# Score tiles of the last cross attention: three buffers, scores two tiles ahead, for the last token group

## The chip, the cores and the metric

The kernel runs on one core of a Trainium2 chip. The metric is the device time of one launch in microseconds (us). Before the change it is 2673.2 us, the median of 3 runs (2672.94 to 2674.19). The engines are TensorE (PE in the rows; PEld are its weight loads), VectorE (DVE), ScalarE (ACT), GpSimd (POOL) and SyncE (SP, which issues the DMAs). Each engine works through its own instructions strictly in the order in which they were written, and semaphores make it wait for the others.

## The reference

The input is 8 sequences of 256 tokens with 128 features, and a context of 64 vectors for each. Four blocks follow one another: a gated attention to the context, a second attention to the context, a decoder of 6 layers, and a last attention with a layer normalization. The change concerns the end of the decoder and the last block, so this is what must be computed there, cut to that:

```python
def step(t, p):                                   # 6 decoder layers
    tn = _ln(t, norm_g, norm_b)
    t = _mha(tn, tn, skv, sq, sow, sob, tgt_mask) + t     # self attention, 16 heads of 64
    tn = _ln(t, norm_g, norm_b)
    t = _mha(src, tn, ckv, cq, cow, cob, src_mask) + t    # cross attention to 64 context vectors
    tn = _ln(t, pg, pb)
    t = t + (jax.nn.relu(tn @ w1 + b1) @ w2 + b2)         # feed-forward, 512 wide
    return (t, None)
# last block, for each sequence
w = softmax(q @ k.T / sqrt(128), axis=tokens)     # over the tokens, not over the context
x = w @ v + t
out = (x - mean(x)) * rsqrt(var(x) + 1e-6) * gamma + beta
```

## The kernel before

The 2048 tokens are 4 groups of 512 (g = 0 to 3), a group is 4 tiles of 128 tokens (i = 0 to 3). Everything is float32, kept in SBUF; the scores of the self and the cross attention are made from a high and a low part of each operand with three matmuls.

**The plan.** `schedule()` writes one list of steps, `plan`, each a name with its place, such as `("cs", l, g, i)` with layer l. Each engine's program walks this list and issues its own part of each step. So the list is the order on every engine. The main loop lays down the units of the self attention of all layers and groups. Between them `tick()` takes the next steps of chains that run in the background. A chain `cross(l, g, gap)` is started once group g's self attention in layer l has been laid down (`beside_units`, L385 to L386). It holds what comes after: the second layer normalization (`ln_a` to `ln_d`), the cross attention's tiles, the third layer normalization, the feed-forward (`ff1`, `ff2`) and then the next layer's first normalization or, after the last layer, `last_block` (`lb_a` to `lb_h`). When the units are used up, `back.drain()` (L457) takes one step of each remaining chain in turn. At that time two chains are left: that of group 2, in its last tiles, and all of group 3's.

**One cross tile** (128 tokens against 64 context vectors, 16 heads, so 128 x 1024 scores) is made in these steps:

- `cs`: PE multiplies into two PSUM banks, three matmuls each (L657 to L659). DVE adds the mask while it moves each half into an SBUF buffer (L1394), and takes the maxima (L1396).
- `cd`: POOL subtracts the maxima in the buffer (L1676). `ce`: ACT takes the exponential (L1143).
- `cn`: DVE sums (L1408) and takes reciprocals (L1410), POOL multiplies the buffer by them (L1681).
- `ct`: PE transposes the buffer in 8 pieces (L806), ACT copies them to `cpt` (L1148, two copies).
- `co`: PE multiplies `cpt` with the folded values (L821), DVE adds the result to the tokens `t` (L1431).

The buffer is `cP_of(l, g, i)`: `cwork` for nearly all tiles. For the last layer's last group, even tiles have `cwork` and odd ones `pt[:, 1]`. `cs` waits on DVE until the tile that last held its buffer has been transposed; which tile that is, `tile_before` says.

The function `tiles` (L239 to L260) puts the steps of a group's four tiles on a grid: with a distance `gap` of up to 4 ticks between tiles, `cs` and `cd` of a tile stand at 0, `ce` at 1, `cn` at 2, `ct` at 4 and `co` at 5. The last group has a gap of 2, all others of the six layers 6.

**The last block** of a group: `lb_a` projects keys and values (L1007, L1008) and transposes the finished tokens (L1013), which ACT copies (L1239); `lb_b` is the query projection (PE L1020, ACT L1243); `lb_c` the scores (PE L1029), their maximum (DVE L1589) and the exponential (ACT L1247); `lb_d` scales the values (DVE L1597, L1599); `lb_e` multiplies (PE L1044); `lb_f` adds to the tokens (DVE L1608) and begins the statistics; `lb_g` ends them (DVE, ACT L1154 and L1156, POOL L1686 to L1694); `lb_h` normalizes (DVE L1619, L1622, L1624) and stores (SP).

A group's feed-forward is PE L989 and ACT L1234 for `ff1`, PE L998 and DVE L1576 for `ff2`. The subtraction of the mean in a layer normalization, `ln_c`, is DVE L1467; its statistics and square roots are the same lines as in `lb_g`.

PSUM banks are taken in turn from eight; a step that takes one waits until its former content has been read.

Of the kernel before, what the change touches and what calls it, by code (L numbers as in the profile page):

```python
# [19 lines left out]
NLAYER, NH, HD, FF = 6, 16, 64, 512  # L20
# [3 lines left out]
NG, GT = 4, 4  # L24
# [142 lines left out]
def schedule():  # L167
# [3 lines left out]
    back = Background()  # L171
    ln, stat = Slots(2), Slots(3)

    def add(*step):
        plan.append(step)
# [5 lines left out]
    def layer_norm(l, r, g):  # L181
        while ln.full() or stat.full():
            yield []
        j, before = ln.take(*(("pe_ff1", l, g, 3) if r == 2 else ("pool_tn", l, r, g)))
        x, _ = stat.take()
        yield [("ln_a", l, r, g, x)]
        yield [("ln_b", l, r, g, x)]
        yield [("ln_n", l, r, g, x)]
        stat.done(x)
        yield [("ln_c", l, r, g, x, j, before)]  # L190
        yield []
        if r != 2:
            ln.done(j)
        yield [("ln_d", l, r, g, j)]
        return j

    def feed_forward(l, g, j):
        yield []
        yield [("ff1", l, g, 0, j), ("ff1", l, g, 1, j)]
        yield []  # L200
        ln.done(j)
        yield [("ff1", l, g, 2, j), ("ff1", l, g, 3, j)]
        yield []
        yield [("ff2", l, g)] + ([("ld_ff", l + 1)] if g == NG - 1 and l + 1 < NLAYER else [])

    def first_and_second(g, j):
        while stat.full():
            yield []
        x, _ = stat.take()
        yield [("h_a", g, x, j)]  # L210
        yield [("h_b", g, x, j)]
        stat.done(x)
        yield [("h_c", g, x, j)]
        ln.done(j)
        yield [("h_d", g, j)]
        yield []
        for piece in "abcdefgh":
            yield [("q1_" + piece, g)]
        if g == NG - 1:
            yield [("ld_ff", 0)]  # L220
        yield from layer_norm(0, 0, g)
# [17 lines left out]
    def tiles(l, g, gap):  # L239

        at = dict(cs=0, cd=0, ce=1, cn=2, ct=5, co=7) if gap > 4 else dict(cs=0, cd=0, ce=1, cn=2, ct=4, co=5)
        hj = None
        for tick in range(gap * (GT - 1) + at["co"] + 1):
            steps = []
            for step in ("ct", "co", "cs", "cd", "ce", "cn"):
                i, rest = divmod(tick - at[step], gap)
                if rest == 0 and 0 <= i < GT:
                    if step == "cd" and l < 0:
                        continue
                    if step == "co" and l < 0:  # L250
                        if i == 0:
                            while ln.full():
                                yield steps
                                steps = []
                            hj = ln.take("dve_hd", g, 3)
                        steps.append(("co", l, g, i, *hj))
                    else:
                        steps.append((step, l, g, i))
            yield steps
        return hj  # L260

    def beside(one, other):

        one, other = iter(one), iter(other)
        while True:
            a, b = next(one, None), next(other, None)
            if a is None and b is None:
                return
            yield (a or []) + (b or [])

    def folded(l, g):
        for half in range(2):
            yield [("cm", l, g, half)]
            yield []

    def cross(l, g, gap):
        if l >= 0:
            yield from beside(layer_norm(l, 1, g), [[]] + list(folded(l, g)))
        else:
            yield [("ck", g)]  # L280
            yield []
        yield [("vt", l, g, 0)]
        yield []
        yield [("vt", l, g, 1)]
        hj = yield from tiles(l, g, gap)
        if l < 0:
            yield from first_and_second(g, hj[0])
            return
        j = yield from layer_norm(l, 2, g)
        yield from feed_forward(l, g, j)  # L290
        if l + 1 < NLAYER:
            yield from layer_norm(l + 1, 0, g)
        else:
            yield from last_block(g)
# [18 lines left out]
    def pieces(*chain):  # L313
        return iter([[piece] for piece in chain])
# [18 lines left out]
    def joined(*chains):  # L333
        for chain in chains:
            yield from chain

    def gate_chain():
# [12 lines left out]
        k=pieces(("begin",), ("k0",), ("wm",), ("kh",), ("ck", 0)),  # L350
# [6 lines left out]
        g=joined(pieces(("cg", 0, j0)), (piece for piece in first_and_second(0, j0) if piece)),  # L357
# [9 lines left out]
    def where(k):  # L367
        return k // 64, k // 16 % NG, k % 64
# [6 lines left out]
    def v(slot, half, n):  # L375
        add("v", slot // NG, slot % NG, half, n)
# [4 lines left out]
    def beside_units(k):  # L381

        slot, s = k // 16, k % 16
        l, g, u = where(k)
        if s == 3 and slot:  # L385
            back.start(cross(*where(k - 16)[:2], 6 if slot < NLAYER * NG else 2))  # L386
        if k >= total:
            return
        if 3 <= s < 3 + 4:
            v(slot, 1, s - 3)  # L390
        if 11 <= s < 11 + 4 and slot + 1 < NLAYER * NG:
            v(slot + 1, 0, s - 11)
        if g == NG - 1 and l + 1 < NLAYER:
            if s == 0:
                add("ld_self", l + 1, 0)
            if s == 10:
                add("ld_self", l + 1, 1)
            if s in (2, 9):
                add("wv", l + 1, s // 9)
            if s in (7, 13):  # L400
                add("sw", l + 1, s // 13)
            if s == 12:
                add("ld_wo", l + 1, 0)
        if g == 0:
            if s == 4 and l:
                add("ld_wo", l, 1)
            if s == (12 if l == 0 else 3):
                add("ld_cross", l)
            if s == (13 if l == 0 else 9):
                back.start(cross_weights(l))  # L410
            if s == 10 and l == 0:
                back.start(cross(-1, 3, 4))

    for k in range(0, total + 4, 2):
        more, some = k < total, 2 <= k < total + 2
        l, _, u = where(k)
# [57 lines left out]
def decoder_kernel(nc, A, out):  # L474
# [3 lines left out]
    with ExitStack() as ctx:  # L478
# [26 lines left out]
        work = sb("work", [128, 4, 1024])  # L505
        pt = sb("pt", [128, 2, 1024])
        cwork = sb("cwork", [128, 1024])
# [82 lines left out]
            return NT * (l + 1) + GT * g + i  # L590

        def cP_of(l, g, i):
            if (l, g) in ((-1, 0), (-1, 1)):
                return (cwork[:, :], pt[:, 1, :], work[:, 3, :])[(GT * g + i) % 3]
            return pt[:, 1, :] if two_tiles(l, g) and i % 2 else cwork[:, :]

        def two_tiles(l, g):

            return (l, g) == (NLAYER - 1, NG - 1)

        def tile_before(X, l, g, i):

            if (l, g) in ((-1, 0), (-1, 1)):
                return X - 3
            return X - 2 if two_tiles(l, g) and i else X - 1

        def heads(x):
            return x.rearrange("p (h k) -> p h k", h=NH)
# [1342 lines left out]
```

## Time and profile before

| what | value |
|---|---|
| time, median of 3 runs | 2673.2 us (2672.94 to 2674.19) |
| the profiled execution's own time | 2673.76 us |
| its span, first to last instruction | 2671.8 us |
| PE busy | 2522.2 us (94%) |
| DVE, ACT, POOL busy | 2200.9 (82%), 1918.6 (72%), 1503.3 us (56%) |
| mean granted TensorE clock | 0.981 of full |
| chain that ended last | PE 61%, DVE 29%, POOL 5%, ACT 3%, issue 2% |
| slice 39 of 40, slice 40 of 40: PE busy | 7 tenths, 6 tenths |

A row of the timeline says when an instruction began, how long it or a run of like ones took, the engine and the line, output and inputs, and in brackets how long the engine had been idle and which engine's instruction released it. The chain of waits follows the last instruction back to what released it, and so on. In the windows view PEclk is the granted clock as a share of full speed. A PE that has work all the time is bound by nothing else; where it is idle, the bracket tells for whom it waited.

### The profile page before, as it was taken

To read this page: it belongs to the slowest core of one execution; us is meant where nothing else is said; L and a number is where in the kernel's file an instruction comes from. 1 tells how busy PE (TensorE), PEld (TensorE's weight loads), DVE (VectorE), ACT (ScalarE), POOL (GpSimd) and SP (SyncE) were. 2 spreads that over 40 slices of the span, in tenths; PEclk is the share of its full clock that TensorE was granted. 3 is DMA by queue.
4 is the path that set the end of the run, shared out by engine and by line. 5 is a ranking of instruction groups with operands and counts; after the bars stand their busy time and mean duration, and the time that the engine had idled before them with its cause. 6 is when DMAs were issued, how large, how long until landed. Compare 5 with 4: busy or idle time off the path is not lost.

```text
span 2671.8 us, 55351 instructions
## 1 busy us (share of the span) xinstructions
PE 2522.2 (94%) x20284; PEld 2027.1 (76%) x20284; DVE 2200.9 (82%) x6466; ACT 1918.6 (72%) x5162; POOL 1503.3 (56%) x1573
## 2 busy tenths in 40 slices
PE   7688899999999999999999999999999999999976
PEld 4477687787787787787787787778788778777754
DVE  6787787888888888888888888888888887888873
ACT  4466676877777777777787777787777877776742
POOL 4564555665555565565665565665565565564542
PEclk8899899999999999999999999999999999999987
DMA  3000000000000000000000000000000000000000
GB/s 107 4 13 25 1 26 1 9 26 9 10 18 1 12 23 9 10 18 1 13 22 9 10 18 1 13 22 9 10 18 1 13 22 17 11 1 5 1 5 8
DMA packets 20893, 37.32 MB, mean 14 GB/s; under 512 B 2257, under 2 KB 9297, under 8 KB 20625
## 3 DMA queue, kind: packets, MB, share of 16 engines
q1 hardware_dynamic: 20624, 33.79, 3.8%
q8 instruction: 163, 2.67, 0.4%
q14 instruction: 106, 0.86, 0.1%
HBM read 32.74 MB, written 1.05 MB: 13 GB/s over the span
## 4 chain that ended last, share of the span: by engine, by line
PE 61%; DVE 29%; POOL 5%; ACT 3%; issue 2%; DMA 0%; SPq 0%; POOLq 0%
PE ps L951 8%; PE ps L920 8%; DVE work L1551 8%; PE ps L932 8%; DVE lnbuf L1467 6%; PE ps L821 5%; PE ps L657 5%; PE ps L659 5%; PE ps L658 4%; PE ps L965 4%; PE ps L806 3%; PE ps L998 3%; PE ps L989 3%; DVE qk_lo L1530 2%; DVE C_lo L1364 2%; POOL work L1740 2%
## 5 line engine op out<-in xcount | busy, mean ns | idle before, releaser
L1740 POOL TENSOR_TENSOR work<-work,rden 128x512 f32<-128x512 f32 x768 | 784.4, 1043 | 290.8 <-DVE rden L1557 290.6
L1213 ACT ACTIVATE work<-work,nmx 128x256 f32<-128x256 f32 x1536 | 761.9, 500 | 145.9 <-DVE nmx L1551 145.4
L1551 DVE CUSTOM_DVE_ANT_0 work<-ps,maskb,rowscale 128x256 f32<-128x256 f32 x1536 | 634.7, 478 | 63.6 <-PE ps L920 62.8
L1676 POOL TENSOR_TENSOR cwork<-cwork,cmx 128x1024 f32<-128x1024 f32 x94 | 178.9, 1903 | 431.5 <-DVE cmx L1396 431.5
L932 PE MATMUL ps<-ident,work 128*128 128x128 f32 x3072 | 406.6, 277 | 4.8 <-DVE Vp L1378 3.0
L932 PEld LDWEIGHTS ps<-ident,work 128*128 128x128 f32 x3072 | 344.8, 141 | 85.2 <-issue 65.3
L951 PE MATMUL ps<-pt,V 128*64 128x256 f32 x3072 | 376.1, 387 | 1.2 <-DVE qk_lo L1530 1.0
L1681 POOL TENSOR_TENSOR cwork<-cwork,crec 128x1024 f32<-128x1024 f32 x105 | 199.9, 1904 | 228.9 <-DVE crec L1410 228.8
L1199 ACT CAST qk_hi<-ps 128x512 fp32r<-128x512 f32 x384 | 219.9, 590 | 146.3 <-PE ps L659 133.7
L1561 DVE COPY pt<-ps 128x512 f32<-128x512 f32 x384 | 257.4, 676 | 73.4 <-PE ps L932 67.1
L1213 ACT ACTIVATION_READ_ACCUMULATOR work<-work,nmx 128x1 f32 x1536 | 291.0, 189 | 0.0
L951 PEld LDWEIGHTS ps<-pt,V 128*64 128x64 f32 x3072 | 204.5, 137 | 111.5 <-issue 2.0
L1530 DVE TENSOR_TENSOR qk_lo<-ps,qk_hi 128x512 fp32r<-128x512 f32 x384 | 250.1, 678 | 29.9 <-ACT qk_hi L1199 29.8
L920 PE MATMUL ps<-qk_hi 64*128 64x256 f32 x1536 | 244.9, 310 | 13.3 <-DVE qk_lo L1530 8.8
L1219 ACT COPY pt<-ps 128x512 f32<-128x512 f32 x384 | 223.6, 582 | 45.9 <-PE ps L932 45.3
L821 PEld LDWEIGHTS ps<-Vp,cpt 128*128 128x128 f32 x1792 | 221.3, 196 | 13.3 <-issue 3.6
L821 PE MATMUL ps<-Vp,cpt 128*128 128x128 f32 x1792 | 224.9, 280 | 2.9 <-ACT cpt L1148 2.7
L920 PE MATMUL ps<-qk_lo,qk_hi 64*128 64x256 f32 x1536 | 221.5, 279 | 0.0
L920 PE MATMUL ps<-qk_hi,qk_lo 64*128 64x256 f32 x1536 | 221.0, 278 | 0.0
L965 PE MATMUL ps<-wo,oT 128*128 128x128 f32 x1536 | 206.2, 277 | 0.9 <-ACT oT L1223 0.9
L920 PEld LDWEIGHTS ps<-qk_hi 64*128 64x128 f32 x1536 | 149.9, 185 | 74.7 <-issue 54.9
L1467 DVE TENSOR_SCALAR lnbuf<-t,mv 128x128 f32<-128x128 f32 x288 | 179.5, 684 | 27.0 <-POOL mv L1694 27.0
(220 smaller groups left out, 5146.1 us busy)
## 6 DMA issues: line engine op xcount, KB each, us to landing
wo<-in_wo SPq DMA_DIRECT2D x12, 256.0 KB, 2.6
stage<-in_cqT SPq DMA_DIRECT2D x6, 512.0 KB, 3.2
stage<-in_co SPq DMA_DIRECT2D x6, 512.0 KB, 3.2
w<-in_w SPq DMA_DIRECT2D x12, 256.0 KB, 2.8
stage<-in_wv SPq DMA_DIRECT2D x5, 512.0 KB, 5.2
stage<-in_wq SPq DMA_DIRECT2D x10, 256.0 KB, 3.6
stage<-in_wk SPq DMA_DIRECT2D x10, 256.0 KB, 3.3
G<-in_mask SPq DMA_DIRECT2D x8, 256.0 KB, 3.2
```

The source lines that it names most:

```text
L821: m = pe.matmul(ps, cpt[:, 128 * hp:128 * hp + 128], Vp[:, i // 2, hp, :], start=hp == 0, stop=hp == NHP - 1)
L920: m = pe.matmul(pair[h][:, 256 * a:256 * a + 256], ql[p, hp % 2, 0, q], kl[p, hp % 2, 1, k], start=i == 0, stop=i == 2)
L932: m = pe.transpose(ps[:, 256 * kt + 128 * a:256 * kt + 128 * a + 128], P4[:, a, h, 128 * kt:128 * kt + 128], ident[:, :])
L951: m = pe.matmul(ps[64 * h:64 * h + 64, SEQ * b:SEQ * b + SEQ], V[:, 2 * b + kt, e], T[:, 512 * h + 256 * kt:512 * h + 256 * kt + 256], sta ...
L965: m = pe.matmul(ps[:, c], oT[:, c], wo[:, hp, :], start=hp == 0 and a == 0, stop=hp == NHP - 1 and a == GT - 1)
L1213: e = act.activation(P4[:, a, h, :], P4[:, a, h, :], ACT.Exp, bias=nmx[:, x, c:c + 1], scale=-1.0, accum_out=den[:, x, c:c + 1])
L1219: act.copy(T_of(l, u)[:, 0:512], banks.at("tu", l, u, 0)[:, :]).then_inc(up("act_tu", l, u), 1)
L1467: k = dve.tensor_scalar(lnbuf[:, j, 128 * c:128 * c + 128], t[:, GT * g + c, :], mv[:, x, c, 0:1], mv[:, x, c, 1:2], ALU.subtract, ALU.mult)
L1530: dve.tensor_tensor(qk_lo[:, hp % 2, i, :], ps[:, :], f(qk_hi[:, hp % 2, i, :]), ALU.subtract).then_inc(up("dve_qk", l, g, hp, i), 1)
L1551: k = dve.tensor_tensor_reduce(P4[:, a, h, :], ps[:, 256 * a:256 * a + 256], maskb[:, n, :], rowscale[:, n:n + 1], BIG, ALU.add, ALU.min, ...
L1561: dve.tensor_copy(T_of(l, u)[:, 512:1024], banks.at("tu", l, u, 1)[:, :]).then_inc(up("dve_tu", l, u), 1)
L1740: pool.tensor_tensor(P4[:, a, :, :], P4[:, a, :, :], r, ALU.mult).then_inc(up("pool_nm", l, u, a), 1)
```

## The change

For the last layer's last group a function `last_tiles` replaces the grid of `tiles`: in each round it issues `cs` and `cd` of tile i, then `ce` and `cn` of tile i - 1, then `ct` and `co` of tile i - 2. `ce` now stands behind the next tile's `cs`, and a tile's turns (`ct`) behind the scores of two later tiles. There are three buffers: `cwork`, `work[:, 0]` and `work[:, 1]`, used as i modulo 3, so that tiles 0, 1 and 2 wait for the last tile of group 2 and tile 3 for tile 0. `two_tiles` is gone. The last argument of `cross` is 6 for every group in `beside_units`; for the last group it is not used any more, and for the others it was 6 before.

```diff
--- before.py
+++ after.py
@@ -259,6 +259,18 @@
             yield steps
         return hj
 
+    def last_tiles():
+
+        l, g = NLAYER - 1, NG - 1
+        for i in range(GT + 2):
+            if i < GT:
+                yield [("cs", l, g, i), ("cd", l, g, i)]
+            if 1 <= i <= GT:
+                yield [("ce", l, g, i - 1), ("cn", l, g, i - 1)]
+            if i >= 2:
+                yield [("ct", l, g, i - 2)]
+                yield [("co", l, g, i - 2)]
+
     def beside(one, other):
 
         one, other = iter(one), iter(other)
@@ -282,7 +294,10 @@
         yield [("vt", l, g, 0)]
         yield []
         yield [("vt", l, g, 1)]
-        hj = yield from tiles(l, g, gap)
+        if (l, g) == (NLAYER - 1, NG - 1):
+            yield from last_tiles()
+        else:
+            hj = yield from tiles(l, g, gap)
         if l < 0:
             yield from first_and_second(g, hj[0])
             return
@@ -383,7 +398,7 @@
         slot, s = k // 16, k % 16
         l, g, u = where(k)
         if s == 3 and slot:
-            back.start(cross(*where(k - 16)[:2], 6 if slot < NLAYER * NG else 2))
+            back.start(cross(*where(k - 16)[:2], 6))
         if k >= total:
             return
         if 3 <= s < 3 + 4:
@@ -590,19 +605,14 @@
             return NT * (l + 1) + GT * g + i
 
         def cP_of(l, g, i):
+
             if (l, g) in ((-1, 0), (-1, 1)):
                 return (cwork[:, :], pt[:, 1, :], work[:, 3, :])[(GT * g + i) % 3]
-            return pt[:, 1, :] if two_tiles(l, g) and i % 2 else cwork[:, :]
-
-        def two_tiles(l, g):
-
-            return (l, g) == (NLAYER - 1, NG - 1)
+            return (cwork[:, :], work[:, 0, :], work[:, 1, :])[i % 3] if (l, g) == (NLAYER - 1, NG - 1) else cwork[:, :]
 
         def tile_before(X, l, g, i):
 
-            if (l, g) in ((-1, 0), (-1, 1)):
-                return X - 3
-            return X - 2 if two_tiles(l, g) and i else X - 1
+            return X - 3 if (l, g) in ((-1, 0), (-1, 1)) or (l, g) == (NLAYER - 1, NG - 1) and i == 3 else X - 1 - i * ((l, g) == (NLAYER - 1, NG - 1))
 
         def heads(x):
             return x.rearrange("p (h k) -> p h k", h=NH)
```

The order of steps is the same up to `ff1` of group 2 behind the first scores of group 3. Three places show what moves. On PE, from the end of group 2's `ff1` on (scores are L657 to L659, `ff2` L998, turns L806, `co` L821; ten lines further down in the changed file), before:

```order
L806 MATMUL ps6<-ident,cwork 128x128 x4
L806 MATMUL ps1<-ident,cwork 128x128 x4
L657 MATMUL ps4<-C_hi,tn_hi 128x512
L658 MATMUL ps4<-C_lo,tn_hi 128x512
L659 MATMUL ps4<-C_hi,tn_lo 128x512
L657 MATMUL ps7<-C_hi,tn_hi 128x512
L658 MATMUL ps7<-C_lo,tn_hi 128x512
L659 MATMUL ps7<-C_hi,tn_lo 128x512
L998 MATMUL ps0<-w12,hT 128x128 x16
L821 MATMUL ps2<-Vp,cpt 128x128 x8
```

and with the change:

```order
L667 MATMUL ps6<-C_hi,tn_hi 128x512
L668 MATMUL ps6<-C_lo,tn_hi 128x512
L669 MATMUL ps6<-C_hi,tn_lo 128x512
L667 MATMUL ps1<-C_hi,tn_hi 128x512
L668 MATMUL ps1<-C_lo,tn_hi 128x512
L669 MATMUL ps1<-C_hi,tn_lo 128x512
L1008 MATMUL ps4<-w12,hT 128x128 x16
L816 MATMUL ps7<-ident,cwork 128x128 x4
L816 MATMUL ps0<-ident,cwork 128x128 x4
L1017 MATMUL ps2<-stage 128x128
L1018 MATMUL ps2<-stage 128x128
L1023 MATMUL ps3<-ident,t 128x128 x4
```

Tile 2's scores and `ff2` now stand in front of tile 0's turns, and the transpose of the finished tokens (L1023) stands in front of tile 0's `co` (L831). The banks of tile 2's scores are the ones tile 0's scores had.

On ACT, behind the exponential of tile 1 (`ce` is L1143, the copies of turned tiles L1148, those of the last block of group 2 L1239, L1243, L1247), before:

```order
L1148 COPY cpt<-ps 128x512 x2
L1143 ACTIVATE cwork<-cwork 128x1024
L1239 COPY hT<-ps 128x512
L1148 COPY cpt<-ps 128x512 x2
L1143 ACTIVATE pt<-pt 128x1024
L1243 ACTIVATE hT<-ps,cols 128x512
L1148 COPY cpt<-ps 128x512 x2
```

and with the change:

```order
L1158 COPY cpt<-ps 128x512 x2
L1249 COPY hT<-ps 128x512
L1253 ACTIVATE hT<-ps,cols 128x512
L1153 ACTIVATE work<-work 128x1024
L1158 COPY cpt<-ps 128x512 x2
L1257 ACTIVATE hT,csum<-ps,cmx 128x256
L1153 ACTIVATE cwork<-cwork 128x1024
```

The query projection's copy of group 2 (L1253) moves in front of tile 2's exponential, and its own exponential (L1257) in front of tile 3's.

On DVE, from the last tile's addition (L1431) or the one before it to the subtraction of group 3's third normalization (L1467), before:

```order
L1431 TENSOR_TENSOR t<-ps,t 128x128
L1440 BN_STATS st<-t 128x6 x2
L1608 TENSOR_TENSOR lnbuf<-ps,t 128x256 x2
L1440 BN_STATS st<-lnbuf 128x6 x2
L1440 BN_STATS st<-t 128x6 x2
L1447 BN_AGGR mv<-st 128x2 x4
L1440 BN_STATS st<-lnbuf 128x6 x2
L1447 BN_AGGR mv<-st 128x2 x4
L1619 TENSOR_SCALAR lnbuf<-lnbuf,mv 128x128 x4
L1622 TENSOR_TENSOR lnbuf<-lnbuf,rows 128x512
L1624 TENSOR_TENSOR lnbuf<-lnbuf,rows 128x512
L1467 TENSOR_SCALAR lnbuf<-t,mv 128x128 x4
```

and with the change, from the addition of tile 2 on:

```order
L1441 TENSOR_TENSOR t<-ps,t 128x128
L1450 BN_STATS st<-lnbuf 128x6 x2
L1457 BN_AGGR mv<-st 128x2 x4
L1629 TENSOR_SCALAR lnbuf<-lnbuf,mv 128x128 x4
L1632 TENSOR_TENSOR lnbuf<-lnbuf,rows 128x512
L1634 TENSOR_TENSOR lnbuf<-lnbuf,rows 128x512
L1441 TENSOR_TENSOR t<-ps,t 128x128
L1450 BN_STATS st<-t 128x6 x4
L1457 BN_AGGR mv<-st 128x2 x4
L1477 TENSOR_SCALAR lnbuf<-t,mv 128x128 x4
```

The whole of group 2's last block (L1629 to L1634 end it) now stands in front of the addition of tile 3, and the statistics of group 3's normalization (L1450 x4, L1457) stand behind both without anything between them.

## Rows read from the trace of the kernel before

**Rows 1.** Windows view: span, each engine's busy us (x instructions), granted clock, DMA.

```profile
2600.76:2605.00 4.24, 0.00 (x0) 0.00 (x0) 1.73 (x3) 2.32 (x4) 3.76 (x2) 1.00 0.00 0
...
2623.90:2629.40 5.50, 5.50 (x25) 5.05 (x26) 0.67 (x2) 1.17 (x2) 1.90 (x1) 0.50 0.00 0
2629.40:2634.70 5.30, 4.37 (x37) 3.47 (x36) 1.97 (x8) 1.53 (x4) 0.00 (x0) 0.99 0.00 0
...
2642.50:2650.00 7.50, 6.53 (x11) 2.95 (x12) 0.72 (x3) 2.15 (x3) 1.26 (x1) 0.50 0.12 35
```

**Rows 2.** Timeline, tiles 0 to 2: start, us, engine, line, idle before and releaser.

```profile
2595.07 0.69 DVE L1394 TENSOR_TENSOR cwork<-ps,maskrow 128x512 f32<-128x512 f32 x1 [0.17 <-PE ps L659]
...
2601.03 1.21 DVE L1408 TENSOR_REDUCE csum<-cwork 128x16 f32<-128x1024 f32 x1
...
2602.27 0.25 DVE L1410 RECIPROCAL crec<-csum 128x16 f32<-128x16 f32 x1
2603.05 1.90 POOL L1681 TENSOR_TENSOR cwork<-cwork,crec 128x1024 f32<-128x1024 f32 x1
2603.13 1.06 ACT L1143 ACTIVATE pt<-pt 128x1024 f32<-128x1024 f32 x1 [1.10 <-POOL pt L1676]
...
2605.01 1.46 PE L806 MATMUL ps<-ident,cwork 128*128 128x128 f32 x8 [4.25 <-POOL cwork L1681]
...
2607.78 0.69 DVE L1394 TENSOR_TENSOR cwork<-ps,maskrow 128x512 f32<-128x512 f32 x1 [5.26 <-PE ps L659]
```

**Rows 3.** Chain of waits, last cross tiles: start, us, engine, output, line.

```profile
2609.02 3.63 PE ps L998 x32
...
2617.00 0.24 PE ps L659
```

**Rows 4.** Timeline from group 2's feed-forward sum to its query projection.

```profile
2612.69 0.69 DVE L1576 TENSOR_TENSOR t<-ps,t 128x512 f32<-128x512 f32 x1 [0.76 <-PE ps L998]
...
2615.01 0.66 PE L1013 MATMUL ps<-ident,t 128*128 128x128 f32 x4
...
2615.50 1.04 PE L806 MATMUL ps<-ident,pt 128*128 128x128 f32 x8
...
2616.18 1.08 ACT L1148 COPY cpt<-ps 128x512 f32<-128x512 f32 x2
...
2619.53 1.02 PE L1020 MATMUL ps<-hT,stage 128*128 128x512 f32 x2
...
2622.97 0.67 ACT L1243 ACTIVATE hT<-ps,cols 128x512 f32<-128x512 f32 x1
```

**Rows 5.** Timeline, last two cross tiles to the third normalization.

```profile
2623.89 1.97 PE L806 MATMUL ps<-ident,cwork 128*128 128x128 f32 x8 [3.34 <-POOL cwork L1681]
...
2625.68 3.79 PE L821 MATMUL ps<-Vp,cpt 128*128 128x128 f32 x16
...
2631.96 2.02 PE L821 MATMUL ps<-Vp,cpt 128*128 128x128 f32 x16 [0.86 <-ACT cpt L1148]
...
2634.02 0.29 DVE L1431 TENSOR_TENSOR t<-ps,t 128x128 f32<-128x128 f32 x1 [2.16 <-PE ps L821]
...
2642.11 1.11 DVE L1467 TENSOR_SCALAR lnbuf<-t,mv 128x128 f32<-128x128 f32 x4
```

**Rows 6.** Timeline, group 3's own last block, alone on the engines.

```profile
2654.98 0.69 DVE L1576 TENSOR_TENSOR t<-ps,t 128x512 f32<-128x512 f32 x1 [11.76 <-PE ps L998]
...
2660.97 0.16 DVE L1597 RECIPROCAL crec<-csum 128x1 f32<-128x1 f32 x1 [0.63 <-ACT hT L1247]
...
2661.60 0.72 PE L1044 MATMUL ps<-hT 64*128 64x128 f32 x8 [1.92 <-DVE hT L1599]
...
2663.15 0.87 DVE L1440 BATCH_NORM_STATS2 st<-lnbuf 128x6 f32<-128x128 f32 x4
...
2666.47 1.12 DVE L1619 TENSOR_SCALAR lnbuf<-lnbuf,mv 128x128 f32<-128x128 f32 x4 [2.03 <-POOL mv L1694]
...
2668.34 0.69 DVE L1624 TENSOR_TENSOR lnbuf<-lnbuf,rows 128x512 f32<-128x512 f32 x1
```


## The prediction

> **What bounds the kernel now.** The order of reading is the page, the windows of the tail, the timeline there, the chain of waits. The page shows PE busy for 94% of the span and least busy in its first slices and its last two. The change touches only what follows the last units of the self attention, so the question is what these last 80 us wait for. In the windows the reader is to see that PE has nothing at all to do from 2600.76 to 2605.00, and runs at half its clock later, 0.50 from 2623.9 to 2629.4 and from 2642.5 to 2650 [rows 1]. The timeline says why: PE waited 4.25 us at 2605.01 for POOL to finish tile 0, with tile 0's turns first in its queue, and DVE then waited 5.26 us, until 2607.78, for tile 2's scores, which stood behind those turns [rows 2]. The same happens once more: 3.34 us before 2623.89 for tile 2's POOL step [rows 5]. So the bound of this stretch is the round trip of a tile (scores, POOL, ACT, DVE, POOL, turns), of which only two can be under way. DVE's subtraction of group 3's third normalization, at 2642.11, is where all of it ends [rows 5]; behind it comes a serial end with nothing beside it, the last group's feed-forward and last block, to the last DVE instruction at 2669.03 [rows 6] and its store.
>
> **Part 1, what costs nothing.** No instruction is added or removed; the DVE, POOL, ACT and PE work of a tile is the same on another buffer. The group in front keeps its distance of 6, as before. Tiles 1 and 2 wait for group 2's last turns, which PE does before group 3's first scores; tile 3 waits for tile 0's turns, which come two tiles ahead of its scores in PE's own queue. No new wait holds anything there. The stores move with `lb_h`. The two buffers of the normalizations change places between the groups, so group 3's `lb_f` now waits for group 2's store; that is issued about 2627.9, over 20 us before `lb_f` comes.
>
> **Part 2, tile 2 starts earlier.** PE is free at 2605.01 - 4.25 = 2600.76. Now tile 2's scores stand first: six matmuls of 0.24 us [rows 3], 1.4 us, done at 2602.2. DVE is free after tile 0's reciprocal, 2602.27 + 0.25 = 2602.52 [rows 2], and begins tile 2 there and not at 2607.78: 5.3 us earlier. Four instructions of 0.69 us, 2.8, take it to 2605.3.
>
> **Part 3, the path from there.** Tile 1's exponential ended at 2603.13 + 1.06 = 2604.2, so DVE goes straight on with tile 1's sums, 1.21 + 0.25 [rows 2], to 2606.8, and group 2's feed-forward sum, 0.69 [rows 4], to 2607.5. PE has finished `ff2` by then: 2602.2 + 3.63 [rows 3] = 2605.8, and tile 0's turns, 1.04, behind it. The transpose of the finished tokens, 0.66 [rows 4], runs from 2607.6 to 2608.3, then `co` of tile 0, 2.02 [rows 5], to 2610.3, tile 3's scores, 1.4, to 2611.7, and the query projection, 1.02 [rows 4], to 2612.7. ACT: its copy, 0.67 [rows 4], to 2613.4; only behind it stands tile 2's exponential, 1.06, to 2614.5, although POOL had that tile ready about 2607.3; then tile 1's two copies, 1.08 [rows 4], to 2615.6. PE begins `co` of tile 1 after the first copy, about 2615.2, and ends at 2617.2; DVE adds, 0.29 [rows 5], 2617.5. DVE's reciprocal of the last block comes behind it; from that to PE's `lb_e` there were 0.63 us (2660.97 to 2661.60) and `lb_e` is 0.72 [rows 6], so PE is through at 2618.9. Tile 2's turns, 1.04, end at 2619.9, `co` of tile 2 starts behind the first of the two copies, 2620.1, and ends at 2622.1, DVE adds until 2622.4.
>
> Now comes what the order puts in front of tile 3's addition: the rest of group 2's last block. From the first of four statistics to the first subtraction there were 3.32 us (2663.15 to 2666.47), of which half the four statistics, 0.43, is done earlier here: 2.9, to 2625.3. `lb_h` itself is 2.56 (2666.47 to 2668.34 + 0.69) [rows 6], to 2627.9. Tile 3's addition ends at 2628.2. The third normalization's statistics and square roots, 3.32 by the same rows and now with nothing between them, put its subtraction at 2631.5.
>
> The side branch is tile 3 itself: its scores reach DVE about 2610.9, plus 2.8, plus POOL 1.90 (the row of 2603.05), 2615.6; ACT takes it only behind the last block's exponential, to about 2618.4; DVE's sums to 2620.1, POOL to 2622.0, turns to 2623.2 behind `co` of tile 2; its two copies stand behind the two short ACT steps of `lb_g` and end about 2625.0, `co` at 2626.5. That is 1.4 us before `lb_h` ends, so tile 3 waits for DVE's queue and not the other way round.
>
> **The sum.** 2642.11 - 2631.5 = 10.6 us earlier. Where they come from: 5.3 in part 2; the rest from PE's second wait of 3.34 us and the half clock behind it (tile 2's turns and `co` took 1.97 and 3.79 us against 1.04 and 2.02 at full clock [rows 4, 5]), and from the normalization's statistics, which before shared DVE and POOL with `lb_f` to `lb_h` between 2634.02 and 2642.11 (8.1 us against 0.29 + 3.32 now). From the subtraction on nothing differs, 29.7 us to the end of the span. The profiled execution took 2673.76 us by its own time, 1.96 beyond its span; less 10.6 that is 2663.2. The median is 0.56 us under it, so I forecast 2662.6 us.
>
> **The unknown costs.** PE's clock behind the move is the only thing that the trace does not show. Bound from above: `co` of 3.79 and turns of 1.97 us [rows 5] where I have 2.02 and 1.04, each `co` 1.8 and each turn 0.9 more. On the path stand `co` of tiles 1 and 2 and the turns of tile 2: 4.5 us; if it falls already at tile 0's `co`, another 3.2 with tile 3's scores. Bound from below: PE was busy for 6.53 us at 0.50 between 2642.5 and 2650 [rows 1], on the last feed-forward; at full clock up to 3.2 less. I take full clock for the tiles, since PE has work without a long gap from 2593 to 2613 and the waits after that (in front of `co` of tiles 1 to 3 and `lb_e`) are about 1 us or less, and the row nearest to this is 2631.96: a wait of 0.86 us [rows 5] in a stretch whose clock was 0.99 [rows 1]. For the last feed-forward I take 0.50 as before, as PE still waits about 5 us ahead of it (2626.5 to 2631.6; before, 7.8).
>
> The Trainium skill (TensorE: Matmul & The Clock Gate, "HAM oscillation — how this bites in real kernels") says that matmul bursts with waits between them are thrown back to the lower clock, and each burst begins with it. By that rule the bursts from 2613 on would run at 1.2 GHz, and the time would be that of rival A. The trace bears it out behind the waits of 4.25 us (turns of 1.46 us against 1.04) [rows 2, 4] and 3.34, and not behind the one of 0.86.
>
> **Rivals.**
>
> A: PE falls to half its clock in the new stretch, since more of its steps now wait for a round trip of the last block. For it: 5.5 us at 0.50 right behind a wait of 3.34 [rows 1, 5]. Against it: the short waits. Gain 10.6 - 4.5 = 6.1, or 2.9 with tile 0's part: 2667.1 to 2670.3.
>
> B: the last block's hand-offs, now woven into the tiles, are each held up by a tile's step on the same engine, so that `lb_h` ends late and tile 3's addition with it. For it: the exponential of tile 2 stands idle for 6 us behind a copy on ACT, and DVE's order is as strict. Against it: I have put these in already. With six more hold-ups of 1.06 us (an exponential, the usual length of an ACT step here), for `lb_b` to `lb_g`, the gain is 4.2: 2669.0, which counts as no change.
>
> C, slower: PE's order makes the two chains take turns and nothing overlaps. Each matmul of group 2's last block stands in PE's queue until its ACT or DVE answer is back, and the tile steps behind it cannot pass. The price, wholly in series from the end of `ff2` and tile 0's turns, 2606.8: the last block by itself with its feed-forward sum, 14.1 us (group 3's, 2654.98 to 2669.03) [rows 6]; tile 0's `co` 2.3; tile 3 from scores to normalized, 1.4 + 2.8 + 1.90 + 1.06 + 1.46 + 1.90 = 10.5; and three tiles' turns, half a copy and `co`, 3 x 3.6 = 10.8, and 0.3: 2644.8, and 3.3 to the subtraction: 2648.1, 6 us later than before: 2679.2. It decides from the point where tile 3's addition ends after 2638.8, and shows as slower by over 0.2% after 2644.1. Against it: four engines whose queues I could fill above with little idle time, at 2628.2.
>
> D: the change does nothing, because the buffers were not what held tile 2. PE's order says otherwise: its wait of 4.25 us had the scores of tile 2 behind it, which needed nothing but a buffer. It gives 2673.2.
>
> **How the numbers follow.** The forecast, with the last feed-forward at either clock (2659.4 to 2664): 0.72. A: 0.16, of which 0.10 is still faster by over 0.2%. B: 0.06. C: 0.04. D: 0.02. What can be told from no change here is 0.2%, 5.3 us, so faster means under 2667.9 and slower over 2678.5. Faster: 0.72 + 0.10 = 0.82; the same: 0.06 + 0.06 + 0.02 = 0.14; slower: 0.04. The range goes from 2659.2 (forecast and the full clock at the end) to 2668.0, which takes in the nearer half of A and leaves out 0.14 above it and a little below.
>
> **What would show it.** In the profile of the changed kernel: no wait of PE near 2600 to 2605; DVE's tile 2 at about 2602.5; group 2's feed-forward sum at about 2606.8 in place of 2612.69 [rows 4]; `lb_h` at about 2625.3 and tile 3's addition straight behind it with no wait for PE; the third normalization's subtraction at about 2631.5 and from there 29.7 us to the end of the span, or up to 3.2 less if the clock is whole. I am wrong if the subtraction comes after 2636 (then a clock of 0.50 must stand in the windows between 2613 and 2627, or the ACT and DVE queues show waits that I have not put in), or if the stretch after it is longer than before.

## The result, and the profile after

The change takes 2662.1 us, the median of 5 runs (2661.57 to 2662.74); the kernel before, on the same chip, 2673.33 us (2672.94 to 2674.19). The ratio is 0.9956, interval 0.9945 to 0.9967: 11.2 us faster. The forecast was 2662.6 us with a range of 2659.2 to 2668.0.

The profiled execution took 2662.04 us, 2.0 us of that outside its span (2660.0 us). Lines of its page: the span and the busy times.

```profile
span 2660.0 us, 55345 instructions
...
PE 2518.5 (95%) x20284; PEld 2024.0 (76%) x20284; DVE 2201.9 (83%) x6466; ACT 1916.8 (72%) x5162; POOL 1502.5 (56%) x1573
```

No engine's busy time moved by more than 4 us (PE 2522.2 before). Waiting went, not work. The windows view of the tail (span; busy us of PE, its weight loads, DVE, ACT and POOL; granted clock; DMA) shows where.

```profile
2600.00:2606.00 6.00, 6.00 (x48) 5.57 (x47) 5.84 (x10) 3.12 (x6) 5.19 (x3) 1.00 0.00 0
2606.00:2612.00 6.00, 5.99 (x40) 4.85 (x40) 3.53 (x8) 1.89 (x5) 2.34 (x2) 1.00 0.01 3
2612.00:2618.00 6.00, 4.11 (x36) 3.37 (x36) 4.78 (x11) 3.38 (x7) 3.80 (x2) 1.00 0.00 0
2618.00:2624.00 6.00, 4.31 (x37) 3.86 (x36) 2.29 (x12) 2.49 (x6) 2.92 (x6) 1.00 0.00 0
2624.00:2627.00 3.00, 0.99 (x9) 0.80 (x8) 2.90 (x9) 0.00 (x0) 0.00 (x0) 1.00 0.00 0
2627.00:2630.30 3.30, 0.00 (x0) 0.00 (x0) 1.23 (x9) 0.50 (x2) 1.01 (x5) 0.70 0.28 79
...
2632.40:2639.00 6.60, 6.54 (x8) 2.69 (x9) 0.00 (x0) 2.07 (x4) 0.00 (x1) 0.53 0.00 0
```

Where PE had nothing to do for 4.24 us [rows 1] it is now busy for 5.99 to 6.00 of 6 us, and the clock is 1.00 until the last tile is through. Only in the serial end does it fall: no PE work at all from 2627.00 to 2630.30, 0.53 in the last feed-forward.

The timeline of the same stretch (start, us, engine, line, idle before and releaser); line numbers are 10 higher than before.

```profile
2601.83 0.63 DVE L1404 TENSOR_TENSOR work<-ps,maskrow 128x512 f32<-128x512 f32 x1
...
2604.82 1.04 PE L816 MATMUL ps<-ident,cwork 128*128 128x128 f32 x8
...
2605.82 0.63 DVE L1586 TENSOR_TENSOR t<-ps,t 128x512 f32<-128x512 f32 x1
...
2611.23 0.69 ACT L1253 ACTIVATE hT<-ps,cols 128x512 f32<-128x512 f32 x1 [3.44 <-PE ps L1030]
...
2611.81 1.05 ACT L1153 ACTIVATE work<-work 128x1024 f32<-128x1024 f32 x1
...
2613.39 2.05 PE L831 MATMUL ps<-Vp,cpt 128*128 128x128 f32 x16 [0.72 <-ACT cpt L1158]
...
2614.48 1.90 POOL L1691 TENSOR_TENSOR work<-work,crec 128x1024 f32<-128x1024 f32 x1
...
2615.87 0.59 DVE L1609 TENSOR_SCALAR hT<-hT,crec 128x128 f32<-128x128 f32 x1
...
2618.59 2.05 PE L831 MATMUL ps<-Vp,cpt 128*128 128x128 f32 x16 [0.24 <-ACT cpt L1158]
...
2622.97 2.02 PE L831 MATMUL ps<-Vp,cpt 128*128 128x128 f32 x16 [1.45 <-ACT cpt L1158]
...
2623.82 1.11 DVE L1629 TENSOR_SCALAR lnbuf<-lnbuf,mv 128x128 f32<-128x128 f32 x4 [2.04 <-POOL mv L1704]
...
2626.31 0.28 DVE L1441 TENSOR_TENSOR t<-ps,t 128x128 f32<-128x128 f32 x1
2626.62 0.87 DVE L1450 BATCH_NORM_STATS2 st<-t 128x6 f32<-128x128 f32 x4
...
2629.95 1.12 DVE L1477 TENSOR_SCALAR lnbuf<-t,mv 128x128 f32<-128x128 f32 x4 [2.04 <-POOL mv L1704]
...
2632.46 6.71 PE L999 MATMUL ps<-lnbuf,w 128*128 128x512 f32 x8 [0.87 <-ACT lnbuf L1184]
```

DVE begins tile 2 (first row) at 2601.83 and not at 2607.78 [rows 2]; tile 0's turns, in 1.04 instead of 1.46 us, stand behind it without a wait. The last three `co` take 2.02 to 2.05 us, also behind a wait of 1.45; before, tile 2's took 3.79 [rows 5]. Tile 3's addition comes straight behind `lb_h`, with no wait in brackets, and the normalization's four statistics run in one piece.

Executions differ by a few us in when this stretch begins. So all traces below are read from one event that no edit touches: the first mask addition of group 3's tile 0 on DVE (first row of [rows 2]). Only e9 adds instructions ahead of it. The table gives its time, then the distance from it to tile 3's addition, from there to the subtraction of the third normalization, and from that to the end of the span; the last column is the duration of the last `ff1` on PE, read in the same trace.

| kernel | first mask addition | to tile 3's addition | to the subtraction | to the end | last ff1 |
|---|---|---|---|---|---|
| before | 2595.07 | 38.95 | 8.09 | 29.69 | 6.28 |
| the change | 2594.57 | 31.74 | 3.64 | 30.05 | 6.71 |
| e1, two buffers | 2595.09 | 41.77 | 3.65 | 28.79 | 5.42 |
| e2, buffers alone | 2595.62 | 39.06 | 8.10 | 29.72 | 6.30 |
| e3, last block late | 2594.80 | 31.77 | 8.10 | 29.63 | 6.13 |
| e4, normalization first | 2595.19 | 31.96 | 3.65 | 28.50 | 5.19 |
| e5, warm end | 2596.56 | 31.74 | 3.65 | 28.35 | 5.16 |
| e6, before, warm | 2595.38 | 34.93 | 8.10 | 29.69 | 6.26 |
| e8, norm. ahead of lb_g | 2596.43 | 29.43 | 3.65 | 30.19 | 6.07 |
| e9, the same, warm | 2592.83 | 29.35 | 3.66 | 28.86 | 4.59 |
| the change, two more traces | 2595.92, 2595.02 | 31.75, 31.92 | 3.64, 3.64 | 30.09, 28.62 | 6.77, 5.29 |
| e8 again | 2597.34 | 29.65 | 3.65 | 30.26 | 6.19 |

From the first two rows: 7.2 us of the gain lie in front of tile 3's addition, 4.45 in the normalization, 0.5 in front of the stretch, and 0.36 is lost at the end. That is 11.8 us of span.

### The profile page after: what moved, and what is told of

Read it like the earlier page. It is cut to its first block, busy times and chain, and to the rows that moved or that the text cites. A ratio compares the mean times of both kernels' runs of the same rounds, so it can differ in the third digit from the quotient of the medians.

```text
span 2660.0 us, 55345 instructions
## 1 busy us (share of the span) xinstructions
PE 2518.5 (95%) x20284; PEld 2024.0 (76%) x20284; DVE 2201.9 (83%) x6466; ACT 1916.8 (72%) x5162; POOL 1502.5 (56%) x1573
## 3 DMA queue, kind: packets, MB, share of 16 engines
HBM read 32.74 MB, written 1.05 MB: 13 GB/s over the span
## 4 chain that ended last, share of the span: by engine, by line
PE 61%; DVE 29%; POOL 5%; ACT 3%; issue 2%; DMA 0%; SPq 0%; POOLq 0%
PE ps L961 8%; PE ps L930 8%; DVE work L1561 8%; PE ps L942 8%; DVE lnbuf L1477 6%; PE ps L831 5%; PE ps L667 5%; PE ps L669 5%; PE ps L668 5%; PE ps L975 4%; PE ps L816 3%; PE ps L1008 3%; PE ps L999 3%; DVE qk_lo L1540 2%; DVE C_lo L1374 2%; POOL work L1750 2%
## 5 line engine op out<-in xcount | busy, mean ns | idle before, releaser
L831 PEld LDWEIGHTS ps<-Vp,cpt 128*128 128x128 f32 x1792 | 218.5, 194 | 15.3 <-issue 4.2
L831 PE MATMUL ps<-Vp,cpt 128*128 128x128 f32 x1792 | 222.1, 278 | 4.5 <-ACT cpt L1158 4.3
```

Of the source, the lines that this page charges most:

```text
L831: m = pe.matmul(ps, cpt[:, 128 * hp:128 * hp + 128], Vp[:, i // 2, hp, :], start=hp == 0, stop=hp == NHP - 1)
```

## The experiments

### Two buffers, and buffers alone

The first has the order of the change, with two buffers.

```diff
-            return (cwork[:, :], work[:, 0, :], work[:, 1, :])[i % 3] if (l, g) == (NLAYER - 1, NG - 1) else cwork[:, :]
+            return (cwork[:, :], work[:, 0, :])[i % 2] if (l, g) == (NLAYER - 1, NG - 1) else cwork[:, :]
...
+            return X - 2 if (l, g) == (NLAYER - 1, NG - 1) and i else X - 1
```

> The changed order of steps, but two buffers (cwork and work[:, 0] in turn) instead of three. Theory 1, the third buffer lets DVE take tile 2's scores as soon as PE has made them: DVE's tile 2 now waits for tile 0's turns, about 2605.9 in place of 2601.8, and tile 3 for tile 1's turns; the third normalization's subtraction comes about 6 us later, and the time is about 2668 us, half of the gain lost. Rival 2, the gain comes from the order alone (group 2's last block in front of tile 3's addition, the normalization's statistics undisturbed): about 2662 us, as with three.

Measured: 2671.37 us, ratio 0.999 (0.9981 to 1.0): later than I expected. Its timeline, with the windows of the same stretch behind it:

```profile
2606.67 0.69 DVE L1406 TENSOR_TENSOR cwork<-ps,maskrow 128x512 f32<-128x512 f32 x1 [4.16 <-PE ps L818]
...
2611.42 1.11 PE L1025 MATMUL ps<-ident,t 128*128 128x128 f32 x4 [4.21 <-DVE t L1588]
...
2612.32 3.61 PE L833 MATMUL ps<-Vp,cpt 128*128 128x128 f32 x16
...
2623.83 1.90 POOL L1693 TENSOR_TENSOR cwork<-cwork,crec 128x1024 f32<-128x1024 f32 x1
...
2624.61 1.21 DVE L1611 TENSOR_SCALAR hT<-hT,crec 128x128 f32<-128x128 f32 x1
...
2625.96 1.21 PE L1056 MATMUL ps<-hT 64*128 64x128 f32 x8 [3.53 <-DVE hT L1611]
...
2627.10 1.97 PE L818 MATMUL ps<-ident,cwork 128*128 128x128 f32 x8
```

```profile
2606.00:2612.00 6.00, 1.79 (x13) 1.43 (x11) 5.04 (x9) 1.07 (x2) 2.52 (x2) 0.75 0.00 0
2612.00:2618.00 6.00, 6.00 (x27) 5.24 (x26) 0.29 (x1) 0.59 (x1) 1.24 (x1) 0.68 0.01 3
```

DVE waits 4.16 us for tile 0's turns, because tile 2's scores, which PE has made by then, need the buffer that those turns empty; before the change it waited 5.26 us for the scores themselves [rows 2]. DVE's queue holds the feed-forward sum behind these scores, so PE waits 4.21 us for the sum, and the clock falls: tile 0's `co` takes 3.61 us. Further on PE waits again, 3.53 us for the scaling of the values, and tile 2's turns take 1.97 us. Tile 3's addition comes 41.77 us after the first mask addition, later than before. So the order without the third buffer costs 2.8 us in the tiles and gains 4.45 in the normalization. I had priced the missing buffer by its wait and not by the half clock behind it.

The second keeps the order of before and only uses three buffers.

```diff
-            return pt[:, 1, :] if two_tiles(l, g) and i % 2 else cwork[:, :]
+            return (cwork[:, :], pt[:, 1, :], work[:, 0, :])[i % 3] if two_tiles(l, g) else cwork[:, :]
...
-            return X - 2 if two_tiles(l, g) and i else X - 1
+            if two_tiles(l, g):
+                return X - 3 if i == 3 else X - 1 - i
+            return X - 1
```

> The order of before on every engine, but three buffers (cwork, pt[:, 1], work[:, 0]) for the last group's tiles. Theory 1: PE's queue still has tile 0's turns in front of tile 2's scores, so its wait of 4.25 us stays and nothing changes, 2673.3 us within 1. Rival: the buffer's own wait on DVE was part of the cost, and the time falls by 2 us or more.

Measured: 2674.61 us, ratio 1.0002 (0.9992 to 1.0011), and all distances as before to within 0.11 us. PE's queue, not the buffer, holds tile 2 there. Neither half of the change gains anything of the 7.2 us in the tiles by itself.

### The last block late, and the normalization in front of it

Both keep three buffers and the scores two tiles ahead; the steps of group 2's last block stand near their former places. In the first the normalization shares its stretch with `lb_f` to `lb_h`, as before.

```diff
+    ... ct.3.1 co.3.1 ce.3.3 lb_b.2 cn.3.3 ct.3.2 co.3.2 lb_c.2 ct.3.3 lb_d.2
+    co.3.3 lb_e.2 ln_a.3 lb_f.2 ln_b.3 lb_g.2 ln_n.3 lb_h.2
```

> Three buffers and the scores two tiles ahead as in the change, but the steps of group 2's last block stand where they stood before, behind the tiles' steps, with lb_f to lb_h again woven into group 3's third normalization. Theory 1: tile 3's addition comes 2 to 3 us earlier than in the change (no lb_h in front of it), and the normalization takes 8 us again instead of 3.6, so the time is 1.5 to 2 us above the change, about 2664 us. Rival 2, the gain is that the last block moved ahead: most of it is lost, 2668 us or more.

The second differs only in its last steps.

```diff
-    co.3.3 lb_e.2 ln_a.3 lb_f.2 ln_b.3 lb_g.2 ln_n.3 lb_h.2
+    co.3.3 lb_e.2 ln_a.3 ln_b.3 ln_n.3 lb_f.2 ln_c.3 ln_d.3 lb_g.2 ff1.3.0 ff1.3.1 lb_h.2
```

> As the kernel with the last block late, but group 3's third normalization runs first and lb_f to lb_h stand behind its steps, beside the feed-forward. Theory 1: the subtraction comes about 3 us earlier than in the change, 2659 us. Rival (the serial end is bound by PE's clock, and moving group 2's work there delays it): 2662 us or more.

Measured: 2666.62 us (0.9971, 0.996 to 0.9982) and 2662.33 (0.9956, 0.994 to 0.9973). Timeline of the first:

```profile
2617.03 1.09 PE L834 MATMUL ps<-ident,work 128*128 128x128 f32 x8 [1.95 <-POOL work L1709]
...
2618.45 3.59 PE L849 MATMUL ps<-Vp,cpt 128*128 128x128 f32 x16 [0.33 <-ACT cpt L1176]
...
2626.57 0.29 DVE L1459 TENSOR_TENSOR t<-ps,t 128x128 f32<-128x128 f32 x1 [2.16 <-PE ps L849]
2626.89 0.49 DVE L1468 BATCH_NORM_STATS2 st<-t 128x6 f32<-128x128 f32 x2
2627.29 0.74 DVE L1636 TENSOR_TENSOR lnbuf<-ps,t 128x256 f32<-128x256 f32 x2
...
2632.18 1.11 DVE L1647 TENSOR_SCALAR lnbuf<-lnbuf,mv 128x128 f32<-128x128 f32 x4 [2.05 <-POOL mv L1722]
...
2634.67 1.11 DVE L1495 TENSOR_SCALAR lnbuf<-t,mv 128x128 f32<-128x128 f32 x4
```

and of the second:

```profile
2627.15 0.29 DVE L1459 TENSOR_TENSOR t<-ps,t 128x128 f32<-128x128 f32 x1 [2.16 <-PE ps L849]
2627.47 0.87 DVE L1468 BATCH_NORM_STATS2 st<-t 128x6 f32<-128x128 f32 x4
...
2630.80 1.11 DVE L1495 TENSOR_SCALAR lnbuf<-t,mv 128x128 f32<-128x128 f32 x4 [0.88 <-POOL mv L1722]
```

The pair prices the normalization: 8.10 us from tile 3's addition to the subtraction where DVE does `lb_f` in between and all of `lb_h` first, 3.65 where it doesn't. The medians lie 4.3 us apart, with ends of 29.63 and 28.50 us. In both, tile 3's addition is as early as in the change (31.77, 31.96, 31.74), and the second kernel is about as fast as the change, with the end of the last block behind the normalization. So the gain does not hang on the last block standing in front of tile 3's addition. The path there is another one, though: nothing of `lb_g` and `lb_h` is in front of that addition here, and I had expected it some 3 us earlier. The first two rows show what took this back: PE waits 1.95 us for POOL, and `co` behind it takes 3.59 us, about 1.5 more than at the full clock. The second kernel's time is the one its rival named (2662 us or more), but not for that reason: its end, 28.50 us, is no longer than in any trace of the change.

### The change once more, and a warm end

The change itself ran beside the next three kernels.

> The change itself, as the measure for the three kernels beside it: 2662 us within 1; the subtraction of the third normalization 12 us earlier than before.

Measured: 2663.69 us, ratio 0.9962 (0.9947 to 0.9977), 0.7 us above the expected band. Counted from the first mask addition the subtraction comes 11.65 us earlier than before.

The next adds five matmuls of 512 columns into a free bank, read by nobody, in front of the last `ln_d`, to keep PE's clock up in the end.

```diff
+            extra = {('ln_d', 5, 2, 3): 5}
...
+                for n in range(extra.get((step, *where[:3]), 0)):
+                    ps, before = banks.take("warm", step, *where[:3], n, free=())
+                    on.wait_ge(*at(*before))
+                    pe.matmul(ps[:, :], ident[:, :], G[:, 0:512], start=True, stop=True)
```

> The change, with five matmuls of 128x512 more, whose result nobody reads, put in PE's queue behind tile 3's co, in the wait of 5.4 us in front of the last group's third normalization. If the clock of 0.50 behind that wait is what the last feed-forward pays, ff1's eight rows fall from 6.7 to about 3.8 us and the time by 3 us, to about 2659 us. Rival: the extra matmuls run into the normalization's transposes or do not hold the clock, and the time is 2662 us or more.

Measured: 2662.08 us, ratio 0.9955 (0.994 to 0.997). Timeline, the added matmuls and the last `ff1`:

```profile
2626.83 4.46 PE L1071 MATMUL ps<-G,ident 128*128 128x512 f32 x10
...
2634.31 5.16 PE L999 MATMUL ps<-lnbuf,w 128*128 128x512 f32 x8 [0.87 <-ACT lnbuf L1189]
```

The last `ff1` took 5.16 us and not the 6.77 of the change beside it. The clock was 1.00 in the added matmuls and in the transposes behind them (2632.30 to 2633.50), and yet 0.50 in the first part of `ff1` (2634.30 to 2636.90): this is the rival, the matmuls do not hold the clock. Half of the expected gain came, and even that isn't secured: a later trace of the change without any added matmul (below) has 5.29. The clock in the last feed-forward comes back sooner or later by the execution, and five matmuls in that place do not settle when.

### The kernel before, with the clock held up

Four such matmuls stand in front of tile 0's turns and three in front of tile 2's, in the order and with the buffers of before. This measures what the half clock cost there.

```diff
+            extra = {('ct', 5, 3, 0): 4, ('ct', 5, 3, 2): 3}
```

> The kernel before, with four such matmuls in PE's wait of 4.25 us and three in that of 3.34 us. Rival 3, the gain of the change is PE's clock: with the clock kept whole the time falls by 8 us or more, to 2665 us or below. Theory 1: only the steps that ran at 0.50 gain, tile 2's scores, turns and co of tile 2, about 4 us, so about 2669 us; the round trip of a tile stays.

Measured: 2670.08 us, ratio 0.9984 (0.9974 to 0.9993). Timeline, the added matmuls first, then a row of the windows:

```profile
2600.70 3.60 PE L1061 MATMUL ps<-G,ident 128*128 128x512 f32 x8
...
2605.11 1.10 PE L806 MATMUL ps<-ident,cwork 128*128 128x128 f32 x8 [0.82 <-POOL cwork L1686]
...
2606.94 0.69 DVE L1399 TENSOR_TENSOR cwork<-ps,maskrow 128x512 f32<-128x512 f32 x1 [4.21 <-PE ps L659]
...
2623.83 2.02 PE L821 MATMUL ps<-Vp,cpt 128*128 128x128 f32 x16 [0.33 <-ACT cpt L1153]
...
2638.41 1.11 DVE L1472 TENSOR_SCALAR lnbuf<-t,mv 128x128 f32<-128x128 f32 x4
```

```profile
2618.00:2624.00 6.00, 4.92 (x19) 2.44 (x19) 3.51 (x6) 2.54 (x4) 4.56 (x3) 1.00 0.00 0
```

With the clock at 1.00 tile 2's `co` takes 2.02 and not 3.79 us [rows 5], and tile 3's addition comes 34.93 us after the first mask addition: 4.0 earlier than before, 3.2 later than in the change. DVE still waits 4.21 us for tile 2's scores. The granted clock is now 1.00 from 2600 to 2636, as it is in the tiles of the change, so what is left between the two is not the clock. Of the 7.2 us in the tiles about 4.0 are the slow clock behind the waits, and 3.2 go with the round trip, that is with order and buffers.

### A version that goes further

The tables say what is left: tile 3's addition stands behind `lb_h` in DVE's queue. Here the third normalization goes ahead of `lb_g` and `lb_h`; everything up to `ct` of tile 2 is as in the change.

```diff
+    ... cn.3.3 lb_e.2 ct.3.2 lb_f.2 co.3.2 ct.3.3 co.3.3
+    ln_a.3 ln_b.3 ln_n.3 ln_c.3 lb_g.2 ln_d.3 lb_h.2
```

> The change's order and buffers up to tile 3, but group 3's third normalization (ln_a to ln_c) follows tile 3's addition at once, and lb_g and lb_h of group 2 stand behind it, beside the feed-forward. Theory 1: tile 3's addition no longer waits for lb_h (1.3 us) nor its copies for lb_g's ACT steps (1.3 us), so the time falls by about 2.6 us, to about 2659.5 us. Rival: lb_g and lb_h delay the transposes and ff1 behind them, no gain.

Measured: 2661.53 us beside 2663.69 of the change, ratio to before 0.9954 (0.994 to 0.9969). It was measured again beside the change, together with a version (e9) that adds matmuls for the clock: four in front of group 2's third normalization, which lies ahead of the first mask addition, three in front of group 3's and one in front of the last `ff1`.

```diff
+            extra = {('ln_d', 5, 2, 3): 3, ('ff1', 5, 3, 0): 1, ('ln_d', 5, 2, 2): 4}
```

> The change again, as the measure beside the two below: 0.996 of the time before, about 2662.5 us.

> The kernel with the normalization first again, with more rounds, to tell it from the change: 1.5 to 2.5 us below the change if the earlier difference of 2.2 us holds, the same if it was scatter.

> The normalization first, and matmuls of 128x512 whose result nobody reads in PE's waits: four in front of group 2's third normalization, three in front of group 3's and one in front of its ff1. If the clock holds through ff1 its eight rows take about 3.8 us and not 6.1, and group 3's first scores come about 1 us earlier: 2657 to 2658 us. Rival: the clock falls again in ff1, as with five matmuls in one place, and 1.5 us or less is left of it.

Measured: the change 2661.6 us (0.9955, 0.9943 to 0.9968), the new order 2660.21 (0.9952, 0.9939 to 0.9964), with the matmuls 2657.11 (0.9942, 0.9928 to 0.9956; 2656.54 to 2659.84). Two rows of the change and one of the new order, then the one with the matmuls:

```profile
2591.32 2.08 PE L789 MATMUL ps<-H,ctx_u 64*128 64x512 f32 x4
...
2633.10 5.29 PE L999 MATMUL ps<-lnbuf,w 128*128 128x512 f32 x8 [0.87 <-ACT lnbuf L1184]
```

```profile
2633.86 6.19 PE L1017 MATMUL ps<-lnbuf,w 128*128 128x512 f32 x8 [1.71 <-ACT lnbuf L1202]
```

```profile
2590.26 1.13 PE L807 MATMUL ps<-H,ctx_u 64*128 64x512 f32 x4 [1.08 <-DVE Vp L1411]
...
2622.18 0.29 DVE L1464 TENSOR_TENSOR t<-ps,t 128x128 f32<-128x128 f32 x1 [2.93 <-PE ps L849]
...
2625.84 1.11 DVE L1500 TENSOR_SCALAR lnbuf<-t,mv 128x128 f32<-128x128 f32 x4 [2.04 <-POOL mv L1727]
...
2629.05 4.59 PE L1017 MATMUL ps<-lnbuf,w 128*128 128x512 f32 x8 [0.24 <-ACT lnbuf L1207]
```

The new order brings the subtraction 2.3 us nearer to the first mask addition (33.08 and 33.30 against 35.38 to 35.56). It gives back 0.8, since ACT now copies the normalized tokens behind the square roots of `lb_g` and PE waits 1.71 us, not 0.87, before `ff1`. In time the difference to the change was 2.2 us at first and 1.4 us in the second measurement, where the runs of the two overlap (2659.26 to 2662.88 against 2660.96 to 2662.48).

With the matmuls every run (2659.84 at most) is below every run of the change beside it (2660.96 at least), 4.5 us in the median. From the first mask addition to the end it takes 61.9 us, the three traces of the change 64.2 to 65.5: 2.3 to 3.6 us. The rest lies ahead of that event. Of the added matmuls four stand there, and the four instructions behind them (L807, L789 in the change) take 1.13 and not 2.08 us. But PE now waits 1.08 us for DVE in front of these, and from group 2's last turns to the first mask addition it is 17.74 us against 17.85 to 18.11 in the change: 0.1 to 0.4 us, not the 1 us that I had expected. Group 2's last turns themselves begin at 2575.09, 1.6 to 2.7 us earlier than in the traces of the change and ahead of any added matmul; why stays open. So the time of e9 is in the expected range partly by an earlier start that its edit doesn't explain. The last `ff1` of 4.59 us is the shortest of all traces, but not the 3.8 of a held clock: the clock was 0.50 in its first 1.45 us.

## Why the prediction was right, and where its steps were off

**Part 1.** Held: e2 shows that buffers alone cost and bring nothing, and no wait for a buffer stands in the timeline after.

**Part 2.** Held. Tile 2 began on DVE at 2601.83, against 2602.52, 0.5 us of it because the whole stretch began earlier. What I didn't say is how little of this is the buffer's or the order's own doing: e1 and e2 show that each needs the other.

**Part 3.** The order of events was as told: tile 3's addition waits for DVE's queue, behind `lb_h` and not for its own `co`, which ended at 2624.99, 1.4 us before `lb_h`, the slack that I had worked out. The subtraction came at 2629.95, not 2631.5. Of these 1.55 us, 0.5 is the earlier start. The other 1.05 are a bias of the sum: from the feed-forward sum (2605.82, against 2606.8) to tile 1's `co` (2613.39, against 2615.2) I laid whole durations end to end, where neighbours on one engine overlap by 0.1 to 0.2 us in the rows (ACT's row of 2611.23 lasts 0.69, and the exponential starts 0.58 later) and by more on PE (tile 0's `co` of 2607.00 lasts 1.95, and tile 3's scores start 1.70 later). From tile 1's `co` on the distance, less the 0.5, stays at 0.9 to 1.3 us. One step was worse than priced: the scaling of the values, L1609, took 0.59 us and not 0.29.

**The sum.** That the forecast lies only 0.5 us from the measured time is luck: the subtraction came 1.55 us earlier, the end took 0.36 longer, and the profiled execution lay 0.06 below the median and not 0.56 above it, errors of opposite sign. The attribution was loose. I put 5.3 us to tile 2's start and the rest, in one breath, to PE's second wait, the half clock and the normalization. With the figures given there these sum to 15.8 us (5.3 + 3.34 + 2.7 + 4.5) and not to 10.6: they are no sum, and the forecast rests on the path of part 3 alone, in which tile 3's addition must wait for `lb_h`. The runs give 4.0 us to the clock (e6), 3.2 to order and buffers at the same clock (what e6 leaves), 4.45 to the undisturbed normalization (e3 against e4 and the change). For the last I had 8.1 against 3.6, and it measured 8.09 against 3.64. Two slips stand in the range: the forecast less 3.2 is 2659.4 and not 2659.2, and my own chances leave 0.18 above 2668.0 (0.06 of A, B, C and D), not 0.14.

**The clock.** Full clock in the tiles, as taken; rival A did not come. The rows of the tiles stand at 1.00 behind waits of 0.72, 0.24 and 1.45 us, where I had put about 1 or less. The Trainium skill (TensorE: Matmul & The Clock Gate, "HAM oscillation — how this bites in real kernels") has a burst behind a wait start at the lower clock. The waits of its example are for DMA and longer than the 2 us of work between them; it was I who put the rule to waits of about 1 us. The runs agree behind the wait of 4.21 us in e1, where four transposes took 1.11 us against 0.66 [rows 4]. Behind the 1.95 us in e3 the turns still took 1.09 us, and only `co` behind them ran slowly; behind the waits in the tiles of the change nothing did. The last wait alone does not tell it: in e5 `ff1` began at 0.50 behind a wait of 0.87 us.

**The end stretch.** Here a step failed. I had 29.7 us or up to 3.2 less, and said that a longer one would make me wrong; it was 30.05. The last `ff1` took 6.71 us and not 6.28. In the three traces of the change it took 6.71, 6.77 and 5.29, and the end 30.05, 30.09 and 28.62 us. So the stretch isn't a constant that a change of the part in front of it could be read from to 0.4 us, and my test was too fine.

**Rivals B to D.** B: the hold-ups were there (tile 2's exponential began at 2611.81, behind ACT's row of 2611.23), but no more than I had put in. C would have shown an addition of tile 3 after 2638.8; it came at 2626.31. D is excluded by the result.

My expectations for the experiments were off more than the prediction, by 2.6 to 3.4 us in e1, e3, e4 and e5 and by 2.0 in e8, always too fast. In the first three the rows show the same missing term: a wait that an edit leaves or opens costs its own length and the slower matmuls behind it.

## What to carry to other kernels

A buffer more and an order that uses it are one change: half of it gained nothing in the tiles here, or lost. Price a wait of PE with the slow matmuls behind it, which here were 4.0 of the 7.2 us that went with the waits, and give statistics, square root and subtraction of a normalization on the critical path their engines undisturbed: the same instructions took 8.1 us woven into another chain and 3.6 alone.

## What the runs showed of the hardware that I had not expected

DVE's scaling of 128 x 128 values (L1609, L1599 before) takes 0.29 us with POOL idle, as in the kernel before:

```profile
2631.57 0.29 DVE L1599 TENSOR_SCALAR hT<-hT,crec 128x128 f32<-128x128 f32 x1
```

In the change it began at 2615.87, while POOL's multiplication of 2614.48 ran to 2616.38, and took until 2616.46. In e1 it began at 2624.61, beside POOL's of 2623.83 to 2625.73, and took until 2625.82, 1.21 us. Both times it ended 0.08 to 0.09 us after POOL. In e2, e3, e4 and e6, with POOL idle at that point, it took 0.29 us, in the remaining traces, beside POOL, 0.58 or 0.59. This agrees with the Trainium skill (SBUF — State Buffer, "Who interferes with whom"): DVE and POOL share a pair of ports that one instruction holds to its end, and `tensor_scalar` is among the DVE operations that can take it. I had counted the two engines as independent, and the clock as the only unknown.
